# Three more 256-column products at the end of each recurrent step

### What is the reference?

```python
def cell(h, x):
    gi = x @ W_ih + b_ih
    gh = h @ W_hh + b_hh
    i_r, i_z, i_n = jnp.split(gi, 3, axis=-1)
    h_r, h_z, h_n = jnp.split(gh, 3, axis=-1)
    r = jax.nn.sigmoid(i_r + h_r)
    z = jax.nn.sigmoid(i_z + h_z)
    n = jnp.tanh(i_n + r * h_n)
    h_new = (1.0 - z) * n + z * h
    return (h_new, h_new)
```

### Which lines change?

Behind the sparse products of each step but the last, three products are issued whose weights are a 128x128 block of `w_hh` and whose moving operand is 256 columns of the same tensor. They wait for no semaphore and signal none. They go to columns 256 to 511 of the r-gate bank of the other block of steps, which nothing reads.

```diff
@@ -1178,6 +1178,12 @@
                 state = parts[:, c * B:(c + 1) * B, cols] if cols != 3 else parts[:, c * B:(c + 1) * B, 1:3]
                 return pe.matmul(out, w, state, start=False, stop=last, skip_group_check=True)
 
+            def keep_warm(t, times):
+
+                spare = bank[R_BANK[(t // BLK + 1) % 2]][:, D:2 * D]
+                for _ in range(times):
+                    pe.matmul(spare, w_hh[:, 0, 0, 0:P], w_hh[:, 0, 1, 0:D], start=False, stop=False, skip_group_check=True)
+
             for _ in gate_products(k, pe, 0, 0, B - 1, B):
                 pass
             for t in range(S):
@@ -1224,6 +1230,8 @@
                     p.then_inc(s["pair"], 1)
                 elif n == NSC - 1:
                     p.then_inc(s["half"], 1)
+                if t < S - 1:
+                    keep_warm(t, 3)
```

### What did one profiled run look like?

How to read it: one execution, slowest core, us unless ns; L and a number is a source line. 1 busy time by engine, 2 the same in 40 slices (tenths; PEclk the granted TensorE clock), 3 DMA queues, 4 the chain that set the end, 5 groups by cost and what they waited for, 6 DMA issues and landing times. The chain is left out here.

```text
span 896.4 us, 31783 instructions
## 1 busy us (share of the span) xinstructions
PE 822.7 (92%) x13000; PEld 596.1 (67%) x13003; DVE 550.2 (61%) x2114; ACT 384.9 (43%) x1679; POOL 179.6 (20%) x365
## 2 busy tenths in 40 slices
PE   6677897899999999999999999986699999988998
PEld 4566544677787787778787778753266565756654
DVE  7999789655556554444444444447666657466487
ACT  5777566533333333333333333333535363544411
POOL 1000000022322226664222222237000000000100
PEclk9999799955555555555555555557799999999999
DMA  9500000000000000000000000003000001010000
GB/s 293 180 1 0 1 0 1 9 8 4 3 3 4 3 4 3 3 3 3 4 3 3 3 3 3 4 9 129 13 12 7 20 2 23 2 24 1 2 24 24
DMA packets 20684, 18.85 MB, mean 21 GB/s; under 512 B 13210, under 2 KB 18570, under 8 KB 20107
## 3 DMA queue, kind: packets, MB, share of 16 engines
q1 hardware_dynamic: 20392, 17.01, 6.2%
q10 hardware_dynamic: 162, 0.01, 0.0%
HBM read 13.87 MB, written 1.05 MB: 17 GB/s over the span
## 5 line engine op out<-in xcount | busy, mean ns | idle before, releaser
L1179 PEld LDWEIGHTS psum<-parts,w_hh_parts 128*128 128x128 f16 x8192 | 241.0, 104 | 91.7 <-DVE parts L1283 89.9
L1179 PE MATMUL psum<-parts,w_hh_parts 128*128 128x4 f16 (+1 forms) x8192 | 261.2, 168 | 4.4 <-DVE parts L1283 2.5
L1123 POOL TENSOR_SCALAR values<-hot,w_ih 128x256 f16<-128x256 f16 x256 | 122.2, 479 | 266.7 <-DVE parts L1287 217.7
L1221 PE MATMUL psum<-values,hot 128*128 128x256 f16 x512 | 170.2, 436 | 0.0
L1241 ACT ACTIVATE r_gate<-psum 128x8 f32<-128x8 f32 x256 | 46.1, 180 | 237.8 <-PE psum L1179 237.8
L1280 DVE TENSOR_TENSOR_SCAN n_in<-r_gate,psum 128x24 f32<-128x24 f32 x256 | 52.1, 204 | 125.4 <-ACT r_gate L1241 125.2
L1283 DVE TENSOR_TENSOR_SCAN parts<-k_gate,steps 128x24 f16<-128x24 f32 x256 | 54.6, 213 | 82.8 <-ACT steps L1248 82.8
L615 PE MATMUL psum<-w,w_ih_parts 128*128 128x64 f16 (+2 forms) x612 | 89.3, 306 | 0.7 <-PEq L627 0.7
L1221 PEld LDWEIGHTS psum<-values,hot 128*128 128x128 f16 x512 | 75.7, 181 | 0.0
L367 PE MATMUL psum<-hit,ones_bf 128*128 128x64 bf16 x1024 | 48.4, 199 | 18.1 <-DVE hit L482 18.0
L1246 ACT ACTIVATE k_gate<-psum 128x8 f32<-128x8 f32 x256 | 46.3, 181 | 37.5 <-PE psum L1179 0.2
(11 more groups left out here) (340 smaller groups left out, 1233.9 us busy)
## 6 DMA issues: line engine op xcount, KB each, us to landing
w<-in_w_dram SPq DMA_DIRECT2D x2, 1024.0 KB, 10.1
mu_unit<-in_mu_dram SPq DMA_DIRECT2D x1, 2048.0 KB, 16.4
bw<-in_bw_dram SPq DMA_DIRECT2D x2, 1024.0 KB, 19.0
moe_w<-in_moe_w_dram SPq DMA_DIRECT2D x2, 1024.0 KB, 6.2
x_tok<-in_x_dram SPq DMA_DIRECT2D x4, 256.0 KB, 4.1
x_chan<-in_x_chan_dram SPq DMA_DIRECT2D x1, 1024.0 KB, 8.8
mu_unit<-hot SPq DMA_TRANSPOSE x64, 2.4
out_dram<-junk SPq DMA_DIRECT2D x8, 128.0 KB, 1.7
```

The source lines that it names most:

```text
L1123: pool.tensor_scalar(values[:, pair % RING, part, :], k.hot[:, 1, n, :], gated_parts[:, part, n, e:e + 1], 0.0, ALU.mult, ALU.add).then_in ...
L1179: return pe.matmul(out, w, state, start=False, stop=last, skip_group_check=True)
L1221: p = pe.matmul(bank[SPARSE_BANK[c]][:, 0:D], k.hot[:, 0, n, c * P:(c + 1) * P], values[:, pair % RING, part, :], start=(n == 0 and part = ...
```

### How long did it take before?

| | before |
|---|---|
| time, median of 3 runs | 898.66 us |
| the profiled execution's own time | 898.18 us |
| span of the profiled execution | 896.4 us |
| TensorE busy with products | 822.7 us (92%) |
| TensorE busy with weight loads | 596.1 us (67%) |
| VectorE / ScalarE / GpSimd busy | 550.2 / 384.9 / 179.6 us |
| mean granted TensorE clock over the span | 0.743 of full speed |
| the recurrence's last scan of a step (L1283), first and last start | 180.9 and 601.6 us, 256 times |

### Faster or slower?

Change in run time: -0.66%.

The changed kernel takes 892.0 us (median of 20 runs, 889.05 to 905.42) against 898.43 us of before (median of 20): the ratio is 0.9934, 95% interval 0.9917 to 0.9951. It is faster by 0.7%, about 6 us where 16.7 were forecast. Both are of the same kernel.

A forecast was written before the change was run, and what follows sets the result against it. The prediction took a chain through three engines to bound each recurrence step: 255 x 0.07 = 18 us saved, less about 2 us for the first steps at 1.2 GHz, gave 882 us, range 862 to 906 us.

The forecast's parts named there:

- The recurrence is bound by a chain and TensorE isn't late: In each recurrence step, three engines in sequence set the 1.64 us; products start 0.06 us after the scan ends.
- The clock will rise within a few steps: In the recurrence, the added dense products lift TensorE from 1.2 to 2.4 GHz soon after its start.
- a clock that goes up and down: In the recurrence, an alternating clock would end between the fast and slow outcomes; no size or chance of its own.
- It will stay up: Once risen in the recurrence, TensorE's clock remains at 2.4 GHz.
- 0.07 us a step, 18 us in all: Saving in the recurrence at full clock: 255 x 0.07 = 18 us.
- a sooner last result: At the end of a step's 32 products, the final result comes about 0.05 us earlier at full clock.
- the pace of the small products: A step's 32 products nearly keep their speed at full clock, adding a little to the 0.07 us saved.
- About 2 us for the first steps at half clock: At the recurrence's start, steps at 1.2 GHz take about 2 us off the 18 us saved.
- Room of 0.09 us at half clock between the sparse products and the next step, so a step there grows by 0.55 us: In TensorE's queue at 1.2 GHz, 0.64 us of added products exceed the 0.09 us free by 0.55 us.
- The other side: Three products don't raise the clock; every step grows 0.55 us, 140 us in all, ending at 1039 us; slower: 0.21.

The follow-up runs named there:

- ordinary run: The changed kernel run once more with nothing edited, profiled as a typical execution: 891.21 us, span 889.5 us.
- slowest run: The profile on record of the same changed kernel, nothing edited, the longest of its runs: 905.42 us, span 903.6 us.

### Why was the prediction wrong?

The main cause of the measured outcome: the three added 256-column products of each step hold TensorE's clock at 2.4 GHz (granted clock 1.0 instead of 0.5) for most of the recurrence, and that shortens a step from 1.64 to 1.59 us; over the 13 blocks from the third to the fifteenth that is 10.5 us (342.1 to 331.6). Of this 3.0 us are given back in the last block and 0.7 net in the first two, so 6.8 us of the recurrence remain (420.7 to 413.9 us), against a measured ratio of 0.9934, 6 us. With the same three products narrowed to 16 columns the clock stayed at half and the kernel took 910.6 us. With a burst of 13 such products ahead of the recurrence and none in the steps, the first three steps ran at the full clock and had the shorter length (1.59 us for the first), the clock was at half again in the fourth, and the kernel took 897.4 us against 899.3 beside it.

- **The recurrence is bound by a chain and TensorE isn't late.** Right for a plain step, before and after at the full clock: the next step's products start 0.06 us after the end of the scan that releases them in both. Not right before in the two steps of each block of 16 that run the bias products of the n gate: there they started 0.11 us after the scan, and about 0.05 us of these steps' gain is that wait.
- **The clock will rise within a few steps.** Right for an ordinary run (three steps, 6.8 us at half clock). Not in every run: the slowest one needed 19 steps, each up to 0.64 us longer than before, and that alone cost some 10 us. The prediction named a clock that goes up and down, but had no size for it.
- **It will stay up.** This failed. In the last 16 steps there are no more products of the input side for a following block. In every trace in which it was up, the clock falls to half within them, 8.3 us in for the ordinary run and 2.2 us in for the slowest; that the missing input products are the reason is inferred from the place, as no run put them back. There the three added products outlast the time that TensorE has free before the next step, and steps take 1.92 us instead of 1.63. With the three products left out of the last block alone, the block went from 27.7 back to 24.7 us; the kernel's median was 894.4 us, so a gain for the whole isn't shown. Part of the 3.0 us is one step of 2.80 us (1.89 before), in which a small operation of VectorE took 1.07 us instead of 0.44 while GpSimd ran one of 1.15 us; it went away together with the added products. Why the later step meets GpSimd's work so is not settled.
- **0.07 us a step, 18 us in all.** This failed, and it is the step that mattered most: with the burst ahead of the first step and no added product in the last block, the recurrence was 11.3 us shorter (420.7 to 409.4), still not 18. The gain is 0.045 us in a plain step and 0.12 us in the two steps of a block that run the bias products of the n gate (1.71 to 1.59 us), 0.87 us for a block of 16 (26.27 to 25.40). I had put 0.05 us on a sooner last result, read from the lengths of a 256-column product at both clocks (0.42 and 0.27 us, which less the 0.107 us of streaming is 0.043), and 0.02 us on the pace of the small products. The trace has it the other way round: the 32 weight loads went from 0.93 to 0.88 us, and from the end of the last load to ScalarE's activation of the z gate it is 0.13 and 0.14 us. The ends of products are modelled in the profile, and a term built from them had no wait of another engine behind it. Nor did every step gain: in the first two blocks every second step takes 1.74 us in both kernels, as VectorE's last scan takes 0.32 us before and 0.37 after there, beside 0.21 otherwise, while GpSimd is at work.
- **About 2 us for the first steps at half clock.** Right in size: 1.6 us for three steps.
- **Room of 0.09 us at half clock between the sparse products and the next step, so a step there grows by 0.55 us.** Nearly right: a step with input products grew by 0.61 us (1.63 to 2.24), and the first two by 0.48. Of the sum, the 0.64 us of the added products is what the trace shows. The room was 0.06 us, as the sparse products held the engine for 0.46 us and not 0.43, and the 32 products behind took 0.02 us longer (1.04 instead of 1.02). The sum counted the streaming of columns alone: three products of only 16 columns took 0.13 us ahead of the next step and made it 0.05 us longer.
- **The other side, every step at half clock and 1039 us,** didn't come, but its mechanism did, in the first and last stretch of the recurrence.

The Trainium skill, page "TensorE: Matmul & The Clock Gate", section "What's actually happening", says that a hardware block sets the clock "based on how busy the PE has been recently", and it names 1.2 and 2.4 GHz as the two states. The two levels agree with this case (0.50 and 1.00 in the stretches). The profile's busy share doesn't tell the two apart, though: TensorE before was busy for 20.00 of 20.00 us from 400 to 420 us, at 0.50, and 20.00 of 20.00 after, at 1.00. The measurement decides: what differed was the added products, and with 16 columns each instead of 256 they left the clock at 0.50.

The same page, section "Single matmul latency", has the fixed part of one product's time at about 183 ns at half clock and 166 ns at full. From these figures the last result would come 17 ns sooner, an estimate, and not the 50 ns that I read from the modelled ends. The traces, with 0.13 us from the last load to the activation at half clock and 0.14 at full, show no gain of either size, and the measurement decides.

### What carries over to other kernels?

Work that nobody reads can pay where a chain of tiny products runs at TensorE's half clock, but only as much as the chain gains, and small products gain little (0.93 to 0.88 us for 32). Size such filler for the half clock too, since that is where it runs before the clock rises and after it falls, and leave it out where the stage's own products thin out (3.0 us in the last block here; for the whole kernel the saving is not shown). To estimate what a clock gives, measure from the start of the products to the start of the engine that waits for them, not to their recorded ends.

### What did the runs show of the hardware?

- The same program brought the clock back after 3 steps in one run and after 19 in another, with nothing different in the steps between; the times spread over 16 us (889.05 to 905.42) where the kernel before spreads over 5 (896.8 to 901.62). What decides it stays open. Not all of the spread is this: of the slowest run's 14.1 us above the ordinary one, 11.0 lie in the recurrence and 3.0 behind it.
- 32 loads of 128x128 weights with products of 4 or 8 columns took 0.93 us at 1.2 GHz and 0.88 us at 2.4 GHz: doubling the clock speeds this pattern by 5%.
- Three products of 16 columns in each step, which nothing waits for by a semaphore, cost 12 us in all (898.7 to 910.6 us), of which 9.9 lie in the recurrence of the profiled run, 0.05 us in most steps.
